# Adaptive mixture of experts with a quantized feed-forward: gate parts in one pass, mixing weights transposed once, routing and low parts reordered, loads reordered

### What is the reference?

```python
def cond(x, genre, rms_w, wg_W, wg_b, gg_W, gg_b, W1, b1, W2, b2, W3, b3):   # x (2, 512, 128), 8 experts, top 2
    xn = rms_w * (x * rsqrt(mean(x * x, -1) + 1e-6))
    gate = softmax(xn @ wg_W + wg_b + (genre @ gg_W + gg_b))
    cw = gate where it is one of the two largest of 8, else 0
    h1 = relu(einsum('bsh,ehm->bsem', x, W1) + b1)       # W1 (8, 128, 256)
    h2 = relu(einsum('bsem,emn->bsen', h1, W2) + b2)     # W2 (8, 256, 256)
    out_e = einsum('bsen,enh->bseh', h2, W3) + b3        # W3 (8, 256, 128)
    return einsum('bseh,bse->bsh', out_e, cw)
# then: x + ffn(cond(...)), where ffn casts to bf16, divides by input_scale, rounds to float8,
# multiplies by the rounded (128, 128) kernel, rescales and adds a bias
```

### What was edited?

- The high and low parts of the gate's weights stand side by side in one tile of 16 columns: one matmul gives both products with x's high part (rows 0 to 7 and 8 to 15), a second adds x's low part to rows 0 to 7. The transposes back carry 16 rows, and VectorE adds the two parts.
- The mixing weights are laid out by expert and token tile (128 x 64), so that one transpose gives 64 rows; it and its wait stand behind the layer 2 of unit 2.
- On VectorE, the last operations of the mixing weights stand behind the low parts of unit 0's h2 and unit 2's h1; one reduction stands earlier; the copies of the logits stand ahead of the genre copies.
- On ScalarE, W2's high part of expert 1 stands ahead of the exponential, and W3's of expert 0 ahead of unit 0's h2.
- W1 of expert 0 is loaded from ScalarE's queue, so that x's halves follow each other in SyncE's.

```diff
--- before.py
+++ after.py
@@ -111,14 +111,16 @@
         rms_col = sb("rms_col", [P, 1], F32)
         wg_raw = sb("wg_raw", [P, E], F32)
         wg_scaled = sb("wg_scaled", [P, E], F32)
-        wg_hi = sb("wg_hi", [P, E], F32R)
-        wg_lo = sb("wg_lo", [P, E], F32R)
+
+        wg_both = sb("wg_both", [P, 2 * E], F32R)
+        wg_hi, wg_lo = wg_both[:, 0:E], wg_both[:, E:2 * E]
         condT = sb("condT", [G, B], F32)
         genre_lhs = sb("genre_lhs", [G + 2, P], F32)
         genre_rhs = sb("genre_rhs", [G + 2, E], F32)
         gate_bias = sb("gate_bias", [P, E], F32)
         order = sb("order", [P, T, E], F32)
-        logitsT = sb("logitsT", [E, T * P], F32)
+        logitsT = sb("logitsT", [2 * E, T * P], F32)
+        logits_lo = sb("logits_lo", [P, T, E], F32)
         logits = sb("logits", [P, T, E], F32)
         shifted = sb("shifted", [P, T, E], F32)
         top = sb("top", [P, T], F32)
@@ -131,8 +133,9 @@
         chosen1 = sb("chosen1", [P, T, E], F32)
         chosen2 = sb("chosen2", [P, T, E], F32)
         rest = sb("rest", [P, T, E], F32)
-        cw = sb("cw", [P, T, E], F32)
-        cwT = sb("cwT", [E, T * P], F32)
+
+        cw = sb("cw", [P, E, T], F32)
+        cwT = sb("cwT", [E * T, P], F32)
 
         cw_rows = nc.dram_tensor("cw_rows", [E, T * P], F32, kind="Internal").ap()
         cw_bc = sb("cw_bc", [P, E, T * P], F32)
@@ -286,7 +289,6 @@
                 sp.dma_start(cw_bc[:, e, :], cw_rows[e:e + 1, :].partition_broadcast(P)).then_inc(cw_bc_loaded[e], 16)
 
             sp.dma_start(x_tok[:, 0:HT, :], x_tokens[:, 0:HT, :]).then_inc(x_loaded[0], 16)
-            load_weights(0, 0)
             sp.dma_start(x_tok[:, HT:T, :], x_tokens[:, HT:T, :]).then_inc(x_loaded[1], 16)
             sp.dma_start(bias_rows[0:E * MT, :], b1.rearrange("e (m p) -> (e m) p", p=P)).then_inc(bias_loaded, 16)
             sp.dma_start(bias_rows[E * MT:NB, :], b2.rearrange("e (m p) -> (e m) p", p=P)).then_inc(bias_loaded, 16)
@@ -304,8 +306,8 @@
             sp.dma_start(bias_bc[:, :], ffn_bias.partition_broadcast(P)).then_inc(ffn_bias_loaded, 16)
             for l, e in SPLITS[:6]:
                 load_weights(l, e)
-            sp.wait_ge(cwT_ready, 2)
-            sp.dma_start(cw_rows, cwT[:, :]).then_inc(cw_rows_stored, 16)
+            sp.wait_ge(cwT_ready, 1)
+            sp.dma_start(cw_rows.rearrange("e (t q) -> (e t) q", q=P), cwT[:, :]).then_inc(cw_rows_stored, 16)
             sp.wait_ge(cw_rows_stored, 16)
             for e in range(E):
                 broadcast(e)
@@ -435,6 +437,7 @@
                 wait(act, l3_done, s - 1)
                 act.activation(h2_hi[:, slot, :, :], h2[:, slot, :, :], ACT.Copy).then_inc(h2_hi_ready, 1)
 
+            act.dma_start(w_raw[0][:, 0, :, :], W1[0:1, :, :].rearrange("e (k p) n -> p (e k) n", p=P)).then_inc(w_loaded[0][0], 16)
             high_part(0, 0)
             for h in range(2):
                 act.wait_ge(xT_ready, h + 1)
@@ -444,12 +447,12 @@
             relu1(0)
             high_part(0, 1)
             relu1(1)
+            high_part(1, 1)
             act.wait_ge(shifted_ready, 1)
             act.activation(prob[:, :, :], shifted[:, :, :], ACT.Exp).then_inc(prob_ready, 1)
             relu2(0)
-            high_part(1, 1)
+            high_part(2, 0)
             high2(0)
-            high_part(2, 0)
             relu1(2)
             relu2(1)
             high2(1)
@@ -557,20 +560,24 @@
             dve.wait_ge(w_hi_ready[0], 1)
             dve.tensor_tensor(w_lo[0][:, 0, :, :], w_raw[0][:, 0, :, :], w_hi[0][:, 0, :, :].bitcast(F32),
                               ALU.subtract).then_inc(w_lo_ready[0], 1)
+            dve.reduce_sum(sum_sq[:, 0:HT], x_sq[:, 0:HT, :], AX.X)
             x_low(0)
             dve.wait_ge(bias_cols_ps, 1)
             dve.tensor_copy(bias_cols[:, :], z2[0][:, 0:NB + E]).then_inc(bias_cols_ready, 1)
 
             dve.wait_ge(gate_w_loaded, 32)
             link(dve.tensor_scalar(wg_scaled[:, :], wg_raw[:, :], rms_col[:, 0:1], None, ALU.mult))
-            link(dve.tensor_copy(wg_hi[:, :], wg_scaled[:, :]))
-            dve.tensor_tensor(wg_lo[:, :], wg_scaled[:, :], wg_hi[:, :].bitcast(F32), ALU.subtract).then_inc(wg_split, 1)
+            link(dve.tensor_copy(wg_hi, wg_scaled[:, :]))
+            dve.tensor_tensor(wg_lo, wg_scaled[:, :], wg_hi.bitcast(F32), ALU.subtract).then_inc(wg_split, 1)
             x_low(1)
 
             dve.wait_ge(x_sq_ready, 1)
-            dve.reduce_sum(sum_sq[:, 0:HT], x_sq[:, 0:HT, :], AX.X)
             link(dve.reduce_sum(sum_sq[:, HT:T], x_sq[:, HT:T, :], AX.X))
             dve.tensor_scalar(var_eps[:, :], sum_sq[:, :], 1.0 / H, EPS, ALU.mult, ALU.add).then_inc(var_ready, 1)
+
+            for h in range(2):
+                dve.wait_ge(logitsT_ps, h + 1)
+                dve.tensor_copy(logitsT[:, h * N:(h + 1) * N], y[h][0:2 * E, :]).then_inc(logitsT_ready, 1)
 
             dve.wait_ge(consts_ready, 2)
             dve.wait_ge(genre_loaded, 64)
@@ -578,9 +585,6 @@
                 dve.tensor_copy(genre_lhs[0:G, b * PB:(b + 1) * PB], condT[:, b:b + 1].to_broadcast([G, PB]))\
                     .then_inc(genre_lhs_ready, 1)
 
-            for h in range(2):
-                dve.wait_ge(logitsT_ps, h + 1)
-                dve.tensor_copy(logitsT[0:E, h * N:(h + 1) * N], y[h][0:E, :]).then_inc(logitsT_ready, 1)
             h1_low(0)
 
             dve.wait_ge(scales_loaded, 32)
@@ -588,10 +592,12 @@
             dve.wait_ge(gate_bias_ps, 1)
             dve.tensor_copy(gate_bias[:, :], misc[1][:, 0:E]).then_inc(gate_bias_ready, 1)
 
+            dve.wait_ge(logits_ps, 1)
+            logit_parts = misc[0][:, 0:T * 2 * E].rearrange("p (t r e) -> p t r e", r=2, e=E)
+            link(dve.tensor_copy(logits_lo[:, :, :], logit_parts[:, :, 1, :]))
+            link(dve.tensor_tensor(logits[:, :, :], logit_parts[:, :, 0, :], logits_lo[:, :, :], ALU.add))
             dve.wait_ge(inv_rms_ready, 1)
-            dve.wait_ge(logits_ps, 1)
-            link(dve.tensor_tensor(logits[:, :, :], misc[0][:, 0:T * E].rearrange("p (t e) -> p t e", e=E),
-                                   per_token(inv_rms), ALU.mult))
+            link(dve.tensor_tensor(logits[:, :, :], logits[:, :, :], per_token(inv_rms), ALU.mult))
             dve.wait_ge(gate_bias_ready, 1)
             link(dve.tensor_tensor(logits[:, :, :], logits[:, :, :],
                                    gate_bias[:, :].unsqueeze(1).to_broadcast([P, T, E]), ALU.add))
@@ -615,16 +621,16 @@
             link(dve.tensor_tensor(chosen1[:, :, :], chosen1[:, :, :], chosen2[:, :, :], ALU.add))
             dve.wait_ge(prob_ready, 1)
             link(dve.reduce_sum(prob_sum[:, :], prob[:, :, :], AX.X))
-            dve.tensor_tensor(cw[:, :, :], prob[:, :, :], chosen1[:, :, :], ALU.mult)
-            link(dve.reciprocal(prob_inv[:, :], prob_sum[:, :]))
-            dve.tensor_tensor(cw[:, :, :], cw[:, :, :], per_token(prob_inv), ALU.mult).then_inc(cw_ready, 1)
-
             h2_low(0)
             h1_low(2)
-            for h in range(2):
-                dve.wait_ge(cwT_ps, h + 1)
-                dve.tensor_copy(cwT[:, h * N:(h + 1) * N], misc[h][0:E, :]).then_inc(cwT_ready, 1)
+            dve.tensor_tensor(chosen1[:, :, :], prob[:, :, :], chosen1[:, :, :], ALU.mult)
+            link(dve.reciprocal(prob_inv[:, :], prob_sum[:, :]))
+            dve.tensor_tensor(cw[:, :, :].rearrange("p e t -> p t e"), chosen1[:, :, :], per_token(prob_inv), ALU.mult)\
+                .then_inc(cw_ready, 1)
+
             h2_low(1)
+            dve.wait_ge(cwT_ps, 1)
+            dve.tensor_copy(cwT[:, :], misc[0][0:E * T, 0:P]).then_inc(cwT_ready, 1)
 
             def quotient(a, v_lo, v, c):
                 return dve.scalar_tensor_tensor(v, a, inv_hi[:, c:c + 1].bitcast(F32), v_lo, ALU.mult, ALU.add)
@@ -857,14 +863,13 @@
             pe.wait_ge(x_hi_ready, 1)
             layer1(0)
 
+
             pe.wait_ge(wg_split, 1)
-            pe.wait_ge(x_hi_ready, 2)
             for h in range(2):
-                to = y[h][0:E, :]
+                pe.wait_ge(x_hi_ready, h + 1)
+                pe.matmul(y[h][0:2 * E, :], wg_both[:, :], x_hi[:, h, :], start=True, stop=False)
                 pe.wait_ge(x_lo_ready, h + 1)
-                pe.matmul(to, wg_hi[:, :], x_hi[:, h, :], start=True, stop=False)
-                pe.matmul(to, wg_lo[:, :], x_hi[:, h, :], start=False, stop=False)
-                pe.matmul(to, wg_hi[:, :], x_lo[:, h, :], start=False, stop=True).then_inc(logitsT_ps, 1)
+                pe.matmul(y[h][0:E, :], wg_hi, x_lo[:, h, :], start=False, stop=True).then_inc(logitsT_ps, 1)
 
             layer1(1)
 
@@ -872,7 +877,7 @@
             pe.matmul(misc[1][:, 0:E], genre_lhs[:, :], genre_rhs[:, :], start=True, stop=True).then_inc(gate_bias_ps, 1)
             pe.wait_ge(logitsT_ready, 2)
             for c in range(T):
```

(13 more changed lines are left out.)

### What does the profiler show before the change?

The page is one execution under the profiler, slowest core; times in us unless marked ns, Lnnn a source line. Parts: engine busy times, 40 slices in busy tenths (PEclk is TensorE's granted clock), DMA queues, the critical chain, the costliest instruction groups (busy, mean ns, idle before and its releaser), DMA issues.

```text
span 110.3 us, 1465 instructions
## 1 busy us (share of the span) xinstructions
PE 101.1 (92%) x457; PEld 78.8 (71%) x457; DVE 86.5 (78%) x132; ACT 82.9 (75%) x113; POOL 66.6 (60%) x91
## 2 busy tenths in 40 slices
PE   5999999799999999999999999999999999995620
PEld 2566888588888888888888888887878878884410
DVE  1499999975475748989999966666999998689880
ACT  4369699967888888888888888888889998690230
POOL 6739429999999999999999988898000000000000
PEclk9999999999999999999999999999999999999996
DMA  3558300413998537402950000000000001000002
GB/s 108 139 152 239 139 17 26 117 48 88 305 345 289 184 98 225 137 22 82 317 226 0 0 0 0 0 0 6 0 0 0 0 0 75 20 0 0 0 6 95
DMA packets 8471, 9.66 MB, mean 88 GB/s; under 512 B 1632, under 2 KB 7048, under 8 KB 8464
## 3 DMA queue, kind: packets, MB, share of 16 engines
q1 hardware_dynamic: 8336, 9.56, 27.5%
q0 software_dynamic: 128, 0.00, 0.1%
HBM read 9.01 MB, written 0.56 MB: 87 GB/s over the span
## 4 chain that ended last, share of the span: by engine, by line
PE 74%; DVE 17%; DMA 3%; issue 2%; SPq 1%; ACT 0%; DVEq 0%
PE z L814 12%; PE z L813 12%; PE z L812 12%; PE z L797 5%; PE z L798 5%; PE z L801 5%; PE y L847 4%; PE y L849 3%; PE y L848 3%; PE misc L847 3%; PE misc L849 3%; PE misc L848 3%; DMA x_tok<-in_x_dram 3%; DVE h_lo L519 2%; DVE h_lo L525 1%
## 5 line engine op out<-in xcount | busy, mean ns | idle before, releaser
L339 POOL TENSOR_TENSOR w_lo<-w_raw,w_hi 128x256 fp32r<-128x256 f32 (+1 forms) x23 | 29.9, 1302 | 7.0 <-ACT w_hi L411 5.5
L519 DVE TENSOR_TENSOR h_lo<-h,h_hi 128x1024 fp32r<-128x1024 f32 x16 | 21.7, 1355 | 8.0 <-ACT h_hi L421 8.0
L428 ACT ACTIVATE h<-z,bias_cols 128x512 f32<-128x512 f32 x30 | 20.2, 679 | 6.8 <-PE z L814 6.0
L525 DVE TENSOR_TENSOR h_lo<-h,h_hi 128x1024 fp32r<-128x1024 f32 x15 | 20.3, 1357 | 6.1 <-ACT h_hi L436 6.1
L418 ACT ACTIVATE h<-z,bias_cols 128x512 f32<-128x512 f32 x32 | 20.8, 686 | 3.8 <-PE z L801 3.7
L814 PE MATMUL z<-h_lo,w_hi 128*128 128x512 f32 x56 | 22.3, 397 | 0.0
L813 PE MATMUL z<-h_hi,w_lo 128*128 128x512 f32 x56 | 22.2, 396 | 0.0
L812 PE MATMUL z<-h_hi,w_hi 128*128 128x512 f32 x56 | 22.2, 396 | 0.0
L349 POOL CAST w_hi<-w_raw 128x256 fp32r<-128x256 f32 (+1 forms) x19 | 17.9, 943 | 0.0
L421 ACT ACTIVATE h_hi<-h 128x1024 fp32r<-128x1024 f32 x16 | 17.0, 1062 | 0.5
L436 ACT ACTIVATE h_hi<-h 128x1024 fp32r<-128x1024 f32 x15 | 15.9, 1061 | 0.4
(11 more groups left out here) (171 smaller groups left out, 157.8 us busy)
## 6 DMA issues: line engine op xcount, KB each, us to landing
cw_bc<-cw_rows SPq DMA_DIRECT2D x8, 512.0 KB, 4.9
w_raw<-in_L_cond_W_dram SPq DMA_DIRECT2D x16, 128.0 KB, 3.1
w_raw<-in_L_cond_W_dram SPq DMA_DIRECT2D x8, 256.0 KB, 3.2
x_tok<-in_x_dram SPq DMA_DIRECT2D x2, 256.0 KB, 3.0
out_dram<-x_tok SPq DMA_DIRECT2D x1, 256.0 KB, 2.0
out_dram<-x_tok SPq DMA_DIRECT2D x2, 128.0 KB, 2.4
bias_rows<-in_L_cond_b_dram SPq DMA_DIRECT2D x2, 8.0 KB
k_raw<-in_L_ffn_kernel_dram SPq DMA_DIRECT2D x1, 32.0 KB, 3.1
```

The lines of the kernel that those rows point to most:

```text
L339: pool.tensor_tensor(w_lo[l][:, e % SLOTS, :, :], w_raw[l][:, e % 2, :, :], w_hi[l][:, e % SLOTS, :, :].bitcast(F32), ALU.subtract).then_i ...
L428: act.activation(h2[:, slot, m, :], z2[m][:, :], ACT.Relu, bias=bias_col(2, e, m)).then_inc(h2_ready, 1)
L519: dve.tensor_tensor(h1_lo[:, slot, :, :], h1[:, slot, :, :], h1_hi[:, slot, :, :].bitcast(F32), ALU.subtract).then_inc(h1_lo_ready, 1)
L525: dve.tensor_tensor(h2_lo[:, slot, :, :], h2[:, slot, :, :], h2_hi[:, slot, :, :].bitcast(F32), ALU.subtract).then_inc(h2_lo_ready, 1)
```

### How fast was the old version?

| | before |
|---|---|
| time, median of 3 | 111.99 us (111.89 to 112.86) |
| profiled execution | 112.07 us, span 110.3 us |
| TensorE matmul busy | 101.1 us (92%) |
| VectorE busy | 86.5 us (78%) |
| ScalarE busy | 82.9 us (75%) |
| GpSimd busy | 66.6 us (60%) |
| granted TensorE clock | 1.00 in every stretch from 0 to 100 us |

### What was expected?

TensorE's steady matmul stream was taken to set the time; 0.3 + 0.46 + 0.7 + 0.65 = 2.1 us, about 2.3 with the logits chain's added lead, gave 109.7 us, range 109.0 to 110.9.

### Did it help?

Faster: a run takes 1.0% less time than it did.

The changed kernel takes 110.89 us (median of 4, 110.86 to 111.05) against 111.94 us (median of 4, 111.76 to 112.86): ratio 0.990, 95% interval 0.9855 to 0.9944, a gain of 1.05 us where 2.3 us were forecast. Some executions of a kernel take 1 to 2 us longer than its others, and the ratios leave out those more than 1.5% above its fastest. In 19 further executions the kernel before took 111.46 to 113.71 us, median 111.95; its fastest is 0.60 us above the changed kernel's fastest (110.86).

A forecast was written before the change was run, and what follows sets the result against it.

The forecast's parts named there:

- one transpose for eight: Behind unit 2's layer 2: eight transposes of the mixing weights, 1.03 us in all, become one, gaining 0.65 us.
- the ways to a slower kernel: W1's load a microsecond late, VectorE the limit up to layer 3, its GpSimd wait stalling TensorE: about 112.1 us; slower 0.03.
- the earlier high part of W2 (expert 1): On ScalarE, no longer behind the exponential: GpSimd starts its splits over 1 us earlier, helping absorb VectorE's later wait.
- The gate in one pass: At the gate, TensorE loses two of six 0.23 us matmuls: 0.46 us, part only meeting the wait for copied logits.
- The earlier reduction: On VectorE, 0.6 us of reduction moves into idle time, about offsetting some 0.5 us for two extra logits operations.
- a further lead of the same chain: In VectorE's logits chain, added lead raises the forecast gain from 2.1 to about 2.3 us.
- x's halves first: At the start, x's second half directly follows the first, with W1's load on another queue: 0.3 us gained.
- The last operations of the mixing weights behind the low parts: Around the routing, VectorE's last three weight operations, 0.9 us, follow h2's low part, cutting TensorE's wait: 0.7 us.
- GpSimd's quantizing kernel as what may take it back: Near 77 us, VectorE, 2.3 us ahead, will wait for GpSimd's quantizing kernel; most of it should be absorbed.

### Why was the prediction wrong?

The direction was right and the size was not: 1.05 us gained, 2.3 us forecast. A unit is one expert with half of the tokens; the stream is TensorE's work from unit 2's layer 2 on, where one matmul follows another every 0.23 us without a wait. The forecast was that this stream would move 2.3 us forward. It moved 0.48 us (last layer 3 at 98.59 instead of 99.07 us). The failed step is the one that took VectorE's chain up to unit 0's layer 3 to become shorter, so that TensorE's savings ahead of it would count: the chain became 0.19 us longer.

- **The main cause of the gain: one transpose for eight.** Counted as 0.65 us. The kernel before with nothing but this took 111.03 us, within 0.14 us of the whole change (110.89), and from unit 0's layer 3 to the last layer 3 it took 77.77 instead of 78.41 us: 0.64 us, as counted. TensorE runs without a gap behind that place, so what is taken there is kept.
- **The main cause of the shortfall: VectorE, not TensorE, set the time up to layer 3 of unit 0, and the change made VectorE's chain longer.** That layer began at 20.85 us, 0.19 us later than before, behind VectorE's subtraction for h2's low part (layer 2's result less its high part). The prediction had VectorE remaining the limit only among the ways to a slower kernel. Two things lengthened the chain, 0.60 us and 0.50 us, and two shortened it, 0.83 us and 0.19 us; the subtraction itself took 0.11 us longer.
- **GpSimd's subtraction amid the routing, 0.60 us.** The prediction counted the earlier high part of W2 (expert 1) as a benefit to GpSimd. It let GpSimd's 1.37 us subtraction start at 12.96 us, within VectorE's chain of 0.23 us operations, one of which then took 1.20 us and, beside the next subtraction, another 0.76 us. With ScalarE's old order alone put back in the changed kernel, layer 3 began 0.62 us earlier. With GpSimd silent during the routing, and with less to do afterwards, layer 3 began at 19.80 us and the time was 109.92 us, 0.97 us less; but part of that is stretching which the kernel before had as well. The Trainium skill, "SBUF — State Buffer", section "Who interferes with whom", has a VectorE instruction with two SBUF inputs contend with a GpSimd instruction that reads SBUF, for a shared pair of ports that one of them holds exclusively. In the routing the trace agrees: the stretched operations have two SBUF inputs and end within 0.1 us of GpSimd's, while reductions beside GpSimd's subtractions stay at 0.22 us.
- **The gate in one pass cost instead of gaining, 0.50 us.** Counted as up to 0.46 us for two matmuls. TensorE waited at that place anyway (0.53 us for the genre copies, which now stood behind the logits' copies), and the copy and addition of the two parts stood on VectorE's chain. With the gate's three matmuls back the kernel took 110.55 us, and layer 3 began 0.59 us earlier, 0.08 us of it from an earlier start of the logits' chain in that run.
- **The earlier reduction: 0.5 to 0.6 us counted, 0.19 us measured.** The prediction set it against the two operations on the logits, and added some 0.2 us for a further lead of the same chain. VectorE did reach the operation behind the reductions 0.73 us earlier (8.21 against 8.94 us), but that one then took 0.76 instead of 0.20 us and ended at 8.97 us, 0.03 us behind another GpSimd subtraction. Before the change it ended at 9.14 us, 0.02 us behind the same subtraction. So VectorE could keep only as much of its lead as that subtraction had moved.
- **x's halves first: 0.3 us counted, nothing left of it.** TensorE's first layer began 0.5 us earlier, but the first half of x was there 0.26 us later (VectorE's square began at 3.78 instead of 3.52 us), with W1's load now issued beside it, and x's low part began 0.2 us later. When unit 0's layer 2 began, 0.06 us of all that was left. That W1's load is the cause was not run. The fear that this load would start behind ScalarE's 1.28 us table load didn't come true: it was issued at 0.72 us, the table load began at 1.14 us.
- **The last operations of the mixing weights behind the low parts: 0.7 us counted as removed wait.** They took 0.83 us off the chain, but the wait grew from 0.64 to 0.89 us, since the points above put more on, and TensorE came to it earlier. This part was not run alone.
- **GpSimd's quantizing kernel as what may take it back.** It didn't in the changed kernel (ready at 76.41, taken at 76.67 us). It did where the stream was brought forward with ScalarE's old order: VectorE waited 1.6 us, the 0.62 us won at layer 3 were gone by the last layer 3, and the kernel took 112.49 us (111.12 to 112.90). The prediction took most of such a wait to be absorbed. In three traces a wait of 0.39 us was, and of 1.6 us waits 0.60 to 0.77 us came through to TensorE.
- **What stays open.** The profiled executions differ by 1.1 us in span, of which 0.49 us is the stream; the other 0.6 us lies behind VectorE's last addition, in the last stores (2.4 us to land before, 1.7 us after). The forecast had no such term, so more than half of the gain between these two executions is luck. A block of instructions was fetched as the stores ran before the change and not after. Putting nine matmuls back did not bring it back, so its part isn't shown. Nor is it shown that the kernel before always has the slow stores: five of its 19 further executions had a span of 109.7 us, 0.6 us less than the profiled one, and fastest against fastest the gain is 0.60 us, little more than the stream's.

### What carries over to other kernels?

Work taken off an engine counts only where that engine ends the wait: look for the next place where it waits (here layer 3, for VectorE) and sum the other engine's chain up to there, with every small operation added to it. Before moving an operation forward, ask what it releases on a third engine and what runs there at that moment: beside a 1.3 us GpSimd subtraction a 0.23 us operation of VectorE took up to 1.3 us here. And test parts alone: one part of this change carried the gain in the stream, and two others, the gate in one pass and ScalarE's new order, made VectorE's chain longer.

### What did the runs show of the hardware?

- Two engines stretched each other: VectorE's 0.23 us multiply took 1.20 us beside GpSimd's subtraction (1.32 us in another run), and GpSimd's subtraction of 128x256, 0.74 us alone, took 1.68 us when it started 0.15 us behind a 1.23 us subtraction of VectorE.
- An operation with a single SBUF input was held in the same way. VectorE's 0.20 us scaling of the sums of squares (`var_eps`, 128x8) started at 8.21 to 8.94 us in the eight traces, took 0.20 to 0.76 us, and ended each time 0.02 to 0.04 us behind GpSimd's 1.3 us subtraction.
- The order of these meetings is not stable between near-equal kernels. With unit 0's layer 3 at 20.85 and 20.71 us, GpSimd began its constants at 61.09 us after the change and at 63.48 us with nine matmuls added at the end. VectorE, which asks for the result at about 76.6 us, waited 1.59 us in the second and not in the first.
- With nine matmuls of 128 columns added to a 1.9 us wait the time rose from 110.89 to 111.57 us, in five executions with no longer span (109.0 us): 2.1 to 2.8 us lay outside the span instead of 1.8.
